# Landmark logits of the first stage: from a stack reloaded from memory to features computed on chip

## The diff under test

Pairs of neighbouring columns of `yT` are summed (`ylm`) and projected with weights in natural head order (`wqn`, `wkn`); VectorE scales them, adds the bias and, for the keys, keeps either the even or the odd head of each pair by a 0/1 column (`of_pair`). A logits matmul takes 32 rows (two heads) of `qlm` and, at once, the two masked copies of `klm`: 8 fp32 matmuls of 256 columns per block instead of 16 bf16 ones of 128. The reload of `lmstk` (8 transfers a step) goes; the stores of the landmark parts stay, since the second stage reads them. The pipeline has two steps less: the projected block is two ahead of the one with exponentials, not four.

```diff
-            STEPS = range(-5, NB + 1)
+            STEPS = range(-3, NB + 1)
...
 # sync
-                            sp.wait_ge(lm_stored, (b + 2) * ONCES)
-                            for a, which in ((0, Q_PARTS), (1, K_PARTS)):
-                                load_stored_once(sp, lm_parts[b + 1, a], lmstk[:, a], which, lm_loaded)
...
 # vector
+                    def landmark_features(c):
...
+                        dve.wait_ge(lm_ps, c + 1)
+                        if has(c - 2):
+                            dve.wait_ge(s_ps, 2 * c - 2)
...
+                        dve.scalar_tensor_tensor(qlm[c % 2][:], q_, 0.0625, bqn[:].unsqueeze(2).to_broadcast([P, 2, M]),
+                                                 ALU.mult, ALU.add).then_inc(lmf_done, 1)
+                        for x in range(2):
+                            dve.scalar_tensor_tensor(klm[c % 2][:, x], k_, of_pair[:, x:x + 1],
+                                                     bkp[:, x].unsqueeze(2).to_broadcast([P, 2, M]),
+                                                     ALU.mult, ALU.add).then_inc(lmf_done, 1)
...
-                            ln_scale(dve, b + 5, b + 5, ln_rstd_done, y_done)
                         if has(b + 3):
-                            dve.wait_ge(second_done, b + 4)
-                            dve.tensor_tensor(parts[(b + 3) % 2][:, :, 2], rest[:], parts[(b + 3) % 2][:, :, 1],
+                            if has(b + 2):
+                                dve.wait_ge(yT_ps, b + 3)
+                            ln_scale(dve, b + 3, b + 3, ln_rstd_done, y_done)
+                        if has(b + 2):
+                            landmark_features(b + 2)
+                        if has(b + 3):
+                            dve.wait_ge(yT_done, b + 4)
+                            pair = yT[:].rearrange("p k (m two) -> p k m two", two=2)
+                            dve.tensor_tensor(ylm[:], pair[:, :, :, 0], pair[:, :, :, 1], ALU.add).then_inc(ylm_done, 1)
+                        if has(b + 1):
+                            dve.wait_ge(second_done, b + 2)
+                            dve.tensor_tensor(parts[(b + 1) % 2][:, :, 2], rest[:], parts[(b + 1) % 2][:, :, 1],
                                               ALU.subtract).then_inc(parts_done, 1)
                         if has(b):
                             dve.wait_ge(exp_done, 2 * b + 2)
...
 # tensor
                             if f == 0:
-                                pe.wait_ge(lm_loaded, (c + 1) * (2 * LOADS))
+                                pe.wait_ge(lmf_done, (c + 1) * 3)
                             if has(c - 1):
                                 pe.wait_ge(exp_done, 2 * c + f - 1)
-                            for i in range(f * HALF, (f + 1) * HALF):
-                                last = pe.matmul(bank(4 + i // J)[:, (i % J) * M:(i % J + 1) * M], lmstk[0:STACK, 0, i, :],
-                                                 lmstk[0:STACK, 1, i, :], start=True, stop=True)
+                            for a in range(2):
+                                for j in range(2):
+                                    rows = slice((2 * f + j) * 2 * HD, (2 * f + j + 1) * 2 * HD)
+                                    last = pe.matmul(bank(4 + 2 * f + j)[:, a * 2 * M:(a + 1) * 2 * M], qlm[c % 2][rows, a, :],
+                                                     klm[c % 2][rows, :, a, :], start=True, stop=True)
                             last.then_inc(s_ps, 1)
 
+                    def landmark_projections(c):
+
+                        pe.wait_ge(v_done, (c + 1) * NT)
...
+                        for n, w in enumerate((wqn, wkn)):
+                            for a in range(2):
+                                for k in range(NK):
+                                    last = pe.matmul(bank(3)[:, (2 * n + a) * M:(2 * n + a + 1) * M], w[:, k, a * P:(a + 1) * P],
+                                                     ylm[:, k, :], start=k == 0, stop=k == NK - 1)
+                        last.then_inc(lm_ps, 1)
+
                     for b in STEPS:
-                        c = b + 4
+                        c = b + 2
...
                             project_features(pe, 2, wk[0]).then_inc(k_ps, 1)
+                            pe.wait_ge(ylm_done, c + 1)
...
                             project_tokens(pe, 3, wv[0]).then_inc(v_ps, 1)
                         logits(b + 1, 0)
                         logits(b + 1, 1)
-                        if has(b + 5):
-                            pe.wait_ge(y_done, (b + 6) * NT)
+                        if has(c):
+                            landmark_projections(c)
+                        if has(b + 3):
+                            pe.wait_ge(y_done, (b + 4) * NT)
                             if has(b - 1):
                                 pe.wait_ge(col_done, b)
                             transpose_y(pe, yT_ps)
```

More of the change, by code:

```diff
@@ L476, in build @@
             lmparts = [sb(f"lmparts{x}", [P, 2, 3, 2, M], BF16, tmp) for x in range(2)]
-            lmstk = sb("lmstk", [P, 2, H, M], BF16, tmp)
+            wqn = sb("wqn", [P, NK, D], F32, tmp)
+            wkn = sb("wkn", [P, NK, D], F32, tmp)
+            bqn = sb("bqn", [P, 2], F32, tmp)
+            bkn = sb("bkn", [P, 2], F32, tmp)
+            bkp = sb("bkp", [P, 2, 2], F32, tmp)
+            of_pair = sb("of_pair", [P, 2], F32, tmp)
+            ylm = sb("ylm", [P, NK, M], F32, tmp)
+            qlm = [sb(f"qlm{x}", [P, 2, M], F32, tmp) for x in range(2)]
+            klm = [sb(f"klm{x}", [P, 2, 2, M], F32, tmp) for x in range(2)]
             nmax = sb("nmax", [P, H], F32, tmp)
@@ L488, in build @@
                      "v_ps", "q_done", "k_done", "v_done", "rest_done", "second_done", "parts_done", "lm_step",
-                     "lmparts_done", "parts_stored", "lm_stored", "lm_loaded", "s_ps", "max_done", "exp_done",
+                     "lmparts_done", "parts_stored", "lm_stored", "natural_loaded", "ylm_done", "lm_ps", "lmf_step", "lmf_done", "s_ps", "max_done", "exp_done",
                      "rinv_done", "k2_pool", "k2_dve", "k2_stored", "col_ps", "col_done", "start_done", "last_step", "dmax_done",
@@ L493, in build, with head_of @@
              v_ps, q_done, k_done, v_done, rest_done, second_done, parts_done, lm_step,
-             lmparts_done, parts_stored, lm_stored, lm_loaded, s_ps, max_done, exp_done,
+             lmparts_done, parts_stored, lm_stored, natural_loaded, ylm_done, lm_ps, lmf_step, lmf_done, s_ps, max_done, exp_done,
              rinv_done, k2_pool, k2_dve, k2_stored, col_ps, col_done, start_done, last_step, dmax_done,
              all_ps, repeated, ahead_loaded) = (sem("lm_" + n) for n in names)
-            STEPS = range(-5, NB + 1)
+            STEPS = range(-3, NB + 1)
             CHUNK = 2
+            def head_of(i):
+                half_, j, c, which = i // HALF, i % HALF // J, i % J // 2, i % 2
+                return HALF * c + 2 * (2 * half_ + j) + which
             def normalize(eng, c, first, end):
@@ L511, in _ @@
                 def _(sp):
+                    for dst, name in ((wqn, "wqn"), (wkn, "wkn"), (bqn, "bqn"), (bkn, "bkn"), (of_pair, "of_pair")):
+                        sp.dma_start(dst[:], t[name]).then_inc(natural_loaded, 16)
                     for b in STEPS:
                         if has(b + 1):
-                            if has(b):
-                                sp.wait_ge(s_ps, 2 * b + 2)
-                            sp.wait_ge(lm_stored, (b + 2) * ONCES)
-                            for a, which in ((0, Q_PARTS), (1, K_PARTS)):
-                                load_stored_once(sp, lm_parts[b + 1, a], lmstk[:, a], which, lm_loaded)
-                        if has(b + 3):
-                            c = b + 3
+                            c = b + 1
                             sp.wait_ge(lmparts_done, c + 1)
@@ L536, in _ @@
                         if b == NB - 1:
+                            sp.wait_ge(lm_stored, ONCES * NB)
                             load_stored_once(sp, lm_parts[0, 0], qlstk, Q_PARTS, ahead_loaded)
@@ L566, in _ @@
                     for b in STEPS:
+                        if has(b + 1):
+                            landmarks(b + 1)
                         if has(b + 3):
-                            landmarks(b + 3)
-                        if has(b + 5):
-                            ln_rstd(pool, b + 5, ln_stat, pow_step, ln_rstd_done)
+                            ln_rstd(pool, b + 3, ln_stat, pow_step, ln_rstd_done)
                         if has(b - 1):
@@ L589, in exponentials @@
                             for i in range(f * HALF, (f + 1) * HALF):
-                                last = act.activation(expo[b % 2][:, i, :], bank(4 + i // J)[:, (i % J) * M:(i % J + 1) * M],
-                                                      ACT.Exp, bias=nmax[:, i:i + 1], accum_out=rsum[:, i:i + 1])
+                                n = head_of(i)
```

(81 more changed lines are left out.)

## The computation

```python
Q = _split_heads(x @ Wq.T + bq) * scale
K = _split_heads(x @ Wk.T + bk) * scale
Q_lm = Q.reshape(b, h, NUM_LANDMARKS, seg, d).mean(axis=-2)
K_lm = K.reshape(b, h, NUM_LANDMARKS, seg, d).mean(axis=-2)
kernel_2 = softmax(einsum('bhmd,bhnd->bhmn', Q_lm, K_lm))
V = K.swapaxes(-1, -2) / jnp.max(jnp.sum(K, axis=-2))   # in _iterative_inv(kernel_2)
```

## The kernel as it stood

| what | us |
|---|---|
| median of 3 runs | 1954.66 (1950.1 to 1963.02) |
| the profiled execution, its own time | 1960.45 |
| span of its records | 1958.7 |
| first `q` projection of the first stage starts | 96.54 |
| last store of `kernel_2` issued | 351.68 |
| first matmul of the second stage | 370.74 |
| from 200 to 280 us: busy PE, DVE, ACT, POOL | 57.95, 59.46, 59.48, 55.96 |
| from 200 to 280 us: TensorE clock granted, DMA share | 0.84 to 0.87, 0.77 to 0.80 |

### One profiled run, no edit

One profiled execution on the slowest core, in us unless ns is written; L12 is line 12 of the kernel. 1 busy time (PEld: TensorE's weight loads), 2 busy tenths in 40 slices (PEclk: granted clock), 3 DMA queues, 4 the chain that ended last, 5 costly groups with the idle time before them and its releaser, 6 DMA issues. The chain is left out here.

```text
span 1958.7 us, 41541 instructions
## 1 busy us (share of the span) xinstructions
PE 1674.3 (85%) x15606; PEld 1483.6 (76%) x15606; DVE 1277.4 (65%) x3682; ACT 1083.7 (55%) x2718; POOL 504.3 (26%) x1045
## 2 busy tenths in 40 slices
PE   6776774279999999999999999999946898888976
PEld 5655553169999999999999999999945777777764
DVE  2356776346777667766776677667655677777763
ACT  1047766046766676667666666767622444445533
POOL 0066664002222222222222222322211111111100
PEclk7688876579999999999999999999977999999997
DMA  4036878433123311332133203320004344443340
GB/s 143 2 106 172 236 197 253 129 87 89 34 57 87 88 48 42 87 88 55 36 87 88 70 21 88 88 72 2 2 1 130 99 121 130 142 127 119 116 136 17
DMA packets 100279, 180.92 MB, mean 92 GB/s; under 512 B 16421, under 2 KB 78501, under 8 KB 92165
## 3 DMA queue, kind: packets, MB, share of 16 engines
q1 hardware_dynamic: 97774, 174.72, 31.5%
q10 hardware_dynamic: 2304, 3.54, 0.6%
HBM read 112.55 MB, written 78.25 MB: 97 GB/s over the span
## 5 line engine op out<-in xcount | busy, mean ns | idle before, releaser
L840 POOL TENSOR_TENSOR ya<-ey,e 128x32 f32<-128x32 f32 x768 | 282.8, 379 | 800.7 <-ACT e L880 795.8
L1118 PE MATMUL ps<-ey 128*128 128x144 f32 x3072 | 415.4, 289 | 2.9 <-DVE ey L986 2.7
L1118 PEld LDWEIGHTS ps<-ey 128*128 128x128 f32 x3072 | 388.2, 190 | 13.3 <-DVE ey L986 12.9
L880 ACT ACTIVATE e<-ps 128x288 f32<-128x288 f32 x768 | 296.4, 419 | 147.1 <-PE ps L1118 113.7
L1142 PE MATMUL ps<-gu,e 128*128 128x144 f32 x2560 | 346.6, 289 | 0.4 <-DVE gu L974 0.4
L1142 PEld LDWEIGHTS ps<-gu,e 128*128 128x128 f32 x2560 | 322.7, 190 | 10.0 <-issue 9.3
L893 ACT ACTIVATE ey<-ps 128x288 f32<-128x288 f32 x640 | 247.8, 410 | 99.2 <-PE ps L1142 69.8
L974 DVE SCALAR_TENSOR_TENSOR gu<-ey,e 128x256 f32<-128x256 f32 x640 | 270.0, 422 | 0.0
L986 DVE SCALAR_TENSOR_TENSOR ey<-ey,ya 128x32 f32<-128x32 f32 x640 | 115.1, 189 | 188.1 <-ACT ey L893 170.5
L971 DVE SCALAR_TENSOR_TENSOR gu<-e,ey 128x32 f32<-128x32 f32 x768 | 158.8, 211 | 81.4 <-ACT e L880 76.9
L1427 PE MATMUL ps<-mask,identb 128*128 128x256 bf16 x512 | 143.6, 280 | 43.3 <-DVE nmax L1332 17.0
(11 more groups left out here) (175 smaller groups left out, 3048.9 us busy)
## 6 DMA issues: line engine op xcount, KB each, us to landing
k_scratch<-k SPq DMA_DIRECT2D x16, 1024.0 KB, 5.4
k2n<-k_scratch SPq DMA_DIRECT2D x16, 1024.0 KB, 11.4
qstk<-tok_parts SPq DMA_DIRECT2D x16, 768.0 KB, 5.5
kstk<-tok_parts SPq DMA_DIRECT2D x16, 768.0 KB, 8.2
tok_parts<-partsb SPq DMA_DIRECT2D x32, 384.0 KB, 2.6
tok_parts<-tok_parts SPq DMA_DIRECT2D x32, 256.0 KB, 4.9
tok_parts<-partsb SPq DMA_DIRECT2D x32, 256.0 KB, 2.9
tok_parts<-partsa SPq DMA_DIRECT2D x16, 384.0 KB, 2.7
```

Of the source, the lines that this page charges most:

```text
L840: pool.tensor_tensor(ya[:, a], ey[:, a, :, P:EW], e2[:, a, :, P:EW], ALU.add).then_inc(ya_done, 1)
L880: act.activation(e2[:, a], prod(a)[:, :, 0:EW], ACT.Copy).then_inc(sq_act, 1)
L1118: last = pe.matmul(prod(a)[:, i, 0:EW], ey[:, a, i, 0:P], ey[:, a, i, :], start=True, stop=True)
```

## On the chip

The edit cost 2.6% of the run time.

The changed kernel took 2011.57 us (median of 4 runs, 2009.83 to 2013.12) against 1956.57 us before (4 runs): a ratio of 1.0265, with a 95% interval of 1.0226 to 1.0303. It is slower by 55 us.

A forecast was written before the change was run, and what follows sets the result against it. The prediction took a circle from yT to yT to bound the step: 15.0 to 16.2 us, costing about 28 us over 13 steps. Against a shorter drain and two fuller prologue steps, that gave about 5 us slower: 1960 us, range 1940 to 1978.

The forecast's parts named there:

- circle: Chain through VectorE, ScalarE and TensorE from one yT to the next, claimed to set the step at 15.0 to 16.2 us.
- pair sum: VectorE's sum of neighbouring yT columns, waiting for yT; estimated at about 0.4 us from the 1.21 us subtraction.
- third part: VectorE operation that ran beside the transposes before, now made only after the pair sum; priced at 1.21 us.
- second half of the logits: Four TensorE logits matmuls that wait for the second half of the exponentials; priced at 0.9 to 1.8 us.
- landmark projections: Eight half-width TensorE projections between the second half of the logits and the transposes; priced at 0.9 to 1.8 us.
- first maxima: VectorE's first maxima of the next round, made after the third part and before the exponentials; priced at 1.14 us.
- the wait for the reload: TensorE's wait of about 2.8 us a step for the reloaded stack, claimed to go with 8 transfers a step.
- the sum of the circle's links: Step time added up from yT to yT: 15.0 to 16.2 us, about 2.2 above 13.3, costing about 28 us over 13 steps.
- The base of the comparison: Step before the change, from exponential to exponential, taken as 13.3 us.
- the first steps: Prologue of the pipeline: two steps of about 11 us were expected to become full ones.
- the drain: Stretch from the last q projection to the last store, no longer waiting for reloads: about 32 us expected, 57 before.
- The strongest way to the other side: TensorE stays at its high clock, exponentials come early, steps stay at 13.5 us, the drain is shorter: 1933 us.

## Looking back

### Why the prediction was right in its mechanism and wrong in its size

**Main cause.** The change closes a circle through the engines, and its length sets the step: pair sum behind the copy of `yT`, third part and maxima behind the pair sum, exponentials behind the maxima, second half of the logits behind the exponentials, landmark projections and transposes behind that, and the next `yT`. With VectorE's third part, reciprocal and first maxima alone put ahead of the landmark features, the kernel took 1940.0 us in place of 2011.6 (ratio to before 0.9895); with TensorE's landmark projections alone put ahead of the second half of the logits, 1962.9 us (ratio 1.0008). The work was the same each time. Eight matmuls as large, added behind the logits in the kernel before, left its time as it was (ratio 0.9981), so TensorE's added work and its place alone are not the cause. A part of the loss is TensorE's clock, which falls while TensorE waits inside the circle (estimated below at 2.4 us of an 18.4 us step).

**Right: the circle and its way.** The prediction named this circle link by link and said that the wait for the reload would give way to it. After the change TensorE waits 3.9 us a step for the exponentials; before, 2.8 for the reloaded stack. The forecast of "slower" had the right sign, but the time of 1960 us (range 1940 to 1978) missed 2011.6 widely.

**The step that failed: the sum of the circle's links.** The prediction gave the landmark projections 0.9 to 1.8 us and the second half of the logits as much, "each half of an fp32 group that took 3.59 us". From start to start they measured 3.4 us (2.9 to 3.6) and 1.7 us (1.1 to 2.0) on average over 12 steps. The count was wrong for the projections: a `q` projection is four matmuls of 256 columns (the profile's row says x8, two records for each fp32 matmul), and the landmark projections are eight of 128, as many columns, not half. At the high clock, as in the kernel with VectorE's operations moved, they took 1.9 us, about as long as the group's 1.99. The rest is the clock: it falls behind the wait for the exponentials, to 0.50 in the round from 248.57 to 266.18 us, where the second half of the logits took 2.08 us and the equal first half 1.13. The prediction took the low clock as an upper bound of a range; in this kernel the projections ran slow in all 12 steps. That round took 17.6 us, and the steps 18.4 on average, where 15.0 to 16.2 had been summed up; and the terms as written add up to 14.2 to 16.0.

The other links were sized well, as that round shows: pair sum 0.34 us for 0.4, third part with the reciprocal 1.30 for 1.4, first maxima 1.19 for 1.14, first exponential to the second half of the logits 8.16 for 7.86, transposes and copy 1.27 for 1.3.

**The base of the comparison, and the first steps.** The prediction took a step of 13.3 us before the change; ten of them averaged 14.3. Its own sum of 15.0 to 16.2 was thus only about 1.3 us above the step before, where it counted 2.2, which hid part of the error in the links. The 62 us between the first and the last `q` projection are 13 full steps of 18.4 us in place of 14.3, about 54 us where 28 had been forecast; three short steps of about 11 us at the start that became full ones, about 10 us (the prediction had two); and 1 us less in the first two steps.

**Wrong: the drain.** From the last `q` projection to the last store of `kernel_2` the prediction expected 32 us in place of 57, a gain of 25. Measured: 47.6, a gain of 9.7. The last full step, 17 us of it, still goes through the circle, and behind it GpSimd's normalization still waits 5 to 8 us for each store of the block before; before the change it was 2 to 6.

**The strongest way to the other side** that the prediction named (steps of 13.5 us at the high clock, 1933 us) did not come about in the change, but close to it in an experiment: with VectorE's three operations ahead of the features, 12.7 us a step at a granted clock of 1.00, and 1940 us.

**What the clock makes of it.** With eight more matmuls put between the two halves of the logits the kernel took 2007.4 us, so the added work was no cure. But it had two neighbouring steps that ran alike up to the second half of the logits, 12.12 us each; from there to the next `q` projection the one took 4.23 us at full clock, the other 7.07 at the low one. In the change this stretch took 6.6 us on average over 12 steps. So, as an estimate from these figures, the low clock makes 2.4 us of the 18.4 us step, some 28 us over the 12 steps; the 16.0 us that are left against 14.3 before are the order of the circle.

**What stays open.** Why the same wait was at times followed by the low clock and at times not, no run shows; nor which order sets the 12.7 to 12.8 us a step once the circle is opened, with VectorE's operations moved alone or together with the projections.

### What to carry to other kernels

Before a new operation is put into an engine's loop, write down what waits behind it in that engine's order: on VectorE a 0.34 us sum that waits for the transposes took the third part and the maxima with it, and so the next round's exponentials. When several engines each idle in turn and none is full, follow one round from an instruction to its next occurrence; work that can go into a wait on the same engine (the projections into TensorE's, the maxima into VectorE's) left the circle at no cost here. And count matmuls from the code, not from the profile's count, when an fp32 group is used as a price.

### What the runs showed of the hardware

- Four fp32 matmuls of 256 columns on 32 rows, alternating between two row positions, took 1.13 us at full clock; four of 256 columns on all 128 rows took 1.99. The Trainium skill, in "TensorE: Matmul & The Clock Gate", section "Measured speedup vs the span model", lists a speedup of 3.07 for four row tiles of 32 rows. The 1.13 against 1.99 us agrees with it in kind, a gain of 1.8 with two row positions in turn.
- The clock fell after short waits too, but not after each of them: in the kernel with eight matmuls added between the two halves of the logits, eight of 12 steps had a wait of 1.98 or 1.99 us ahead of the second half. In five of them the projections behind it ran at full clock (1.9 us from their start to that of the transposes), in three at the low one (3.6 us). With VectorE's operations moved, waits of up to 1.5 us in 12 steps left the granted clock at 1.00.
- Added TensorE work can be free: eight more fp32 matmuls a step in the kernel before left its time at a ratio of 0.9981. In ten steady steps the `q` projections behind them took 1.99 us each, and 3.4 to 3.8 without them (granted clock 0.93 and 0.82); that this pays for the added work is an inference.
